# Tower loop of a vision model: the product of y moved to step 6 and two passes ahead, with x split on GpSimd

**Profile.** The page is one execution under the profiler, slowest core; times in us unless marked ns, Lnnn a source line. Parts: engine busy times, 40 slices in busy tenths (PEclk is TensorE's granted clock), DMA queues, the critical chain, the costliest instruction groups (busy, mean ns, idle before and its releaser), DMA issues.

```text
span 2818.4 us, 98364 instructions
## 1 busy us (share of the span) xinstructions
PE 2635.6 (94%) x29487; PEld 2145.0 (76%) x29487; DVE 2662.5 (94%) x5178; ACT 2564.7 (91%) x6134; POOL 1981.4 (70%) x2247
## 2 busy tenths in 40 slices
PE   1999999999999999999999999999999997857877
PEld 1888888888888888888888888888888886634444
DVE  8999999999999999999999999999999997669998
ACT  0999999999999999999999999999999995459998
POOL 0788788788788788788788888887887885512222
PEclk9999999999999999999999999999999997669999
DMA  6000000000000000000000000000000000000000
GB/s 145 10 10 10 10 10 9 10 10 9 10 10 10 10 10 10 10 10 10 10 10 10 10 10 10 10 10 10 10 9 10 10 9 2 0 1 7 7 7 8
DMA packets 150717, 34.59 MB, mean 12 GB/s; under 512 B 148299, under 2 KB 148811, under 8 KB 150567
## 3 DMA queue, kind: packets, MB, share of 16 engines
q1 hardware_dynamic: 149399, 33.69, 6.1%
q10 hardware_dynamic: 1296, 0.63, 0.1%
HBM read 9.87 MB, written 2.10 MB: 4 GB/s over the span
## 4 chain that ended last, share of the span: by engine, by line
PE 82%; issue 8%; DVE 4%; POOL 4%; ACT 1%; POOLq 0%; DMA 0%; SPq 0%; DVEq 0%; ACTq 0%
PE bank L1219 40%; PE bank L1235 28%; PE bank L1207 11%; POOL xs L576 2%; PE bank L1201 1%; DVE xmax L820 1%; PE bank L1303 1%; PE bank L1340 1%; PE bank L1310 0%; POOL xs L583 0%; POOL xs L585 0%; POOL xs L518 0%; POOL xs L537 0%; POOL ptlo L486 0%; DVE xs L1031 0%
## 5 line engine op out<-in xcount | busy, mean ns | idle before, releaser
L486 POOL TENSOR_TENSOR ptlo<-pt,pthi 128x375 f16<-128x375 f32 x1640 | 1459.6, 902 | 468.7 <-ACT pthi L615 468.6
L1219 PE MATMUL bank<-ablk,h0hi 125*128 125x150 f16 (+1 forms) x9840 | 1294.3, 239 | 0.9 <-DVE h0lo L898 0.9
L1219 PE MATMUL bank<-ablk,h0lo 125*128 125x150 f16 (+1 forms) x4920 | 1129.5, 239 | 0.0
L898 DVE SCALAR_TENSOR_TENSOR h0lo<-bank,h0hi 125x384 f16<-125x384 f32 x1640 | 907.1, 553 | 58.6 <-ACT h0hi L610 2.8
L615 ACT ACTIVATE pt<-bank 128x375 f32<-128x375 f32 x1640 | 801.8, 489 | 75.8 <-PE bank L1219 3.5
L610 ACT ACTIVATE h0hi<-bank 125x384 f16<-125x384 f32 x1640 | 831.9, 507 | 13.1 <-PE bank L1207 13.1
L1219 PEld LDWEIGHTS bank<-ablk,h0hi 125*128 125x128 f16 x9840 | 839.6, 98 | 4.3 <-DVE h0lo L898 1.2
L615 ACT ACTIVATE pthi<-bank 128x375 f16<-128x375 f32 x1640 | 802.7, 489 | 0.0
L935 DVE SCALAR_TENSOR_TENSOR q<-bank,col,abar 128x375 f32<-128x375 f32 x1230 | 740.0, 602 | 1.0 <-PE bank L1235 0.9
L1207 PEld LDWEIGHTS bank<-w0b,yt 72*128 72x128 f16 x4920 | 400.3, 100 | 226.6 <-DMA yt<-ylo 67.1
L946 DVE TENSOR_REDUCE hbar<-q 128x750 f32 (+1 forms) x615 | 568.9, 925 | 0.2
(11 more groups left out here) (232 smaller groups left out, 2204.2 us busy)
## 6 DMA issues: line engine op xcount, KB each, us to landing
yt<-yhi SPq DMA_DIRECT2D x816, 8.8 KB
yt<-ylo SPq DMA_DIRECT2D x816, 8.8 KB
xs<-in_x SPq DMA_DIRECT2D x20, 360.4 KB, 15.8
xcur<-xs SPq DMA_DIRECT2D x205, 35.2 KB, 2.1
out<-xs SPq DMA_DIRECT2D x16, 128.0 KB, 2.0
ew<-in_ew SPq DMA_DIRECT2D x3, 512.0 KB, 9.6
bn1row<-in_bn1t ACTq DMA_DIRECT2D x1, 320.0 KB, 3.4
bn2row<-in_bn2t ACTq DMA_DIRECT2D x1, 160.0 KB, 3.4
```

The costliest lines, as they stand in the source:

```text
L486: pool.tensor_tensor(ptlo[:, s % PBUF, :], pt[:, s % PBUF, :], pthi[:, s % PBUF, :], ALU.subtract)\
L898: v.scalar_tensor_tensor(h0lo[:, s % HBUF, :], bank[s % 2][0:BLOCK, 0:BLOCKS * C], 0.0, h0hi[:, s % HBUF, :], ALU.max, ALU.subtract).then_ ...
L1219: mm = pe.matmul(bank[2 + s % 2][:, c0:c0 + width], h[:, s % HBUF, b * C:(b + 1) * C], a[0:BLOCK, ABASE[b]:ABASE[b] + width], start=first, ...
```

**Timings so far.**

- median of 3 runs: 2820.88 us (2820.87 to 2822.16)
- the profiled execution: 2820.14 us, span 2818.4 us
- PE busy: 2635.6 us, 94%
- DVE busy: 2662.5 us, 94%
- ACT busy: 2564.7 us, 91%
- POOL busy: 1981.4 us, 70%
- granted TensorE clock, mean: 0.975
- chain that ended last: PE 82%, issue 8%, DVE 4%, POOL 4%

**Computes.**

```python
def _layer(x, A, W, b, g, be, m, v, relu):
    x = jnp.einsum('btvc,co->btvo', x, W)
    x = jnp.einsum('uv,btvo->btuo', A, x)
    x = x + b
    x = (x - m) * (g * jax.lax.rsqrt(v + EPS)) + be
    if relu:
        x = jax.nn.relu(x)
    return x
x = _layer(x, A, W0, b0, g0, be0, m0, v0, relu=True)    # 3 -> 128
x = _layer(x, A, W1, b1, g1, be1, m1, v1, relu=True)    # 128 -> 128
x = _layer(x, A, W2, b2, g2, be2, m2, v2, relu=False)   # 128 -> 64
return x.mean(axis=2)                                   # mean over the 75 nodes
```

**Modification.**

- y's product for a pass is made two passes ahead instead of one, at TensorE's step 6 instead of step 0. Its fp16 parts have two buffers, taken in turn, so the loops of SyncE, ScalarE and VectorE are unrolled by two.
- GpSimd scales x (at its step 1), copies it to fp16 (step 2) and makes the low part (step 4); y's product is then three fp16 matmuls instead of one fp32 matmul, in all passes but the first.
- ScalarE's high part of y moves from step 0 to step 7.
- VectorE sums the two groups that were weighed on GpSimd in one operation at step 0, where it had one each at steps 2 and 5; y's low part stands ahead of it.

```diff
-SUMS = {1: [(-1, [6, 7])], 2: [(-1, [3])], 4: [(0, [1, 2])], 5: [(0, [0])], 7: [(0, [4, 5])]}
+SUMS = {0: [(-1, AWAY)], 1: [(-1, [6, 7])], 4: [(0, [1, 2])], 7: [(0, [4, 5])]}
...
+        xscaled = sb("xscaled", [V, XCOLS])
+        xhi = sb("xhi", [V, XCOLS], F16)
+        xlo = sb("xlo", [V, XCOLS], F16)
+        yhi = sb("yhi", [XCOLS, 2, V], F16)
+        ylo = sb("ylo", [XCOLS, 2, V], F16)
...
+            def x_scale(n):
+                alone(pool, xcur_in, 16 * n + 16)
+                pool.tensor_scalar(xscaled[:, :], xcur[:, :], cols["xscale"][0:V, :], None, ALU.mult).then_inc(x_scaled, 1)
+
+            def x_high_part(n):
+                alone(pool, x_scaled, n)
+                pool.tensor_copy(xhi[:, :], xscaled[:, :]).then_inc(x_high, 1)
+
+            def x_low_part(n):
+                pool.wait_ge(x_high, n)
+                pool.tensor_tensor(xlo[:, :], xscaled[:, :], xhi[:, :], ALU.subtract).then_inc(x_low, 1)
...
                 for s in range(GROUPS):
                     if not (last and s + 1 >= GROUPS):
                         p_low_part(i * GROUPS + s + 1, s + 1)
+                    if not (last or closing):
+                        if s == 1:
+                            x_scale(i + 2)
+                        if s == 2:
+                            x_high_part(i + 2)
+                        if s == 4:
+                            x_low_part(i + 2)
                     if (s - 2) % GROUPS in AWAY and not (first and s < 2):
                         weigh_away(i if s >= 2 else i - 1, (s - 2) % GROUPS)
...
-                    if s == 0 and not last:
+                    if first and s == 0:
+                        y_high(1, 1)
+                    if s == 7 and not (last or closing):
                         act.wait_ge(yt_in[0], 64 * (i + 1))
                         act.wait_ge(yt_in[1], 64 * (i + 1))
-                        y_high(i + 1)
+                        y_high(i + 2, turn)
...
             def y_product(i):
-                pe.wait_ge(xcur_in, 16 * i + 16)
-                pe.matmul(bank[6][0:XCOLS, 0:V], xcur[:, :], at32[:, :], start=True, stop=True).then_inc(y_mm, 1)
+                if isinstance(i, int) and i == 0:
+                    pe.wait_ge(xcur_in, 16)
+                    mm = pe.matmul(bank[6][0:XCOLS, 0:V], xcur[:, :], at32[:, :], start=True, stop=True)
+                else:
+                    pe.wait_ge(x_low, i)
+                    for x, a in ((xhi, ahi), (xhi, alo), (xlo, ahi)):
+                        mm = pe.matmul(bank[6][0:XCOLS, 0:V], x[:, :], a, start=(x is xhi and a is ahi), stop=(x is xlo))
+                mm.then_inc(y_mm, 1)
...
-                    if s == 0 and not last:
-                        y_product(i + 1)
+                    if first and s == 0:
+                        y_product(1)
+                    if s == 6 and not (last or closing):
+                        pe.wait_ge(y_split, i + 2)
+                        y_product(i + 2)
```

More of the change, by code:

```diff
@@ L184, in build @@
         xcur = sb("xcur", [V, XCOLS])
-        yhi = sb("yhi", [XCOLS, V], F16)
-        ylo = sb("ylo", [XCOLS, V], F16)
+        xscaled = sb("xscaled", [V, XCOLS])
[3 more added lines that the diff above has]
+        ylo = sb("ylo", [XCOLS, 2, V], F16)
         yt = sb("yt", [YROWS, 2 * YPAD], F16)
@@ L279, in build @@
         xcur_in = sem("xcur_in")
+        s_xscale = sem("s_xscale")
+        x_scaled = sem("x_scaled")
+        x_high = sem("x_high")
+        x_low = sem("x_low")
         y_mm = sem("y_mm")
@@ L399, in build @@
                  "t", "it", "wscale", "rs", "g1", "beta1", "nbeta1", "absum", "ipyb", "ipra", "ipb", "tmp",
-                 "bm", "pbm", "wb", "pw", "k1", "z1", "isz", "gb", "pg", "sg", "isy", "sy", "p1", "p2", "pm", "pn", "pgw", "s1", "s2", "km", "kn", "kg", "kgi", "ntmp"]
+                 "bm", "pbm", "wb", "pw", "k1", "z1", "isz", "gb", "pg", "sg", "isy", "sy", "p1", "p2", "pm", "pn", "pgw", "s1", "s2", "km", "kn", "kg", "kgi", "ntmp", "px", "xscale", "sy2"]
         cols = {n: col[:, k:k + 1] for k, n in enumerate(names)}
@@ L412, in build, with load_y @@
         per = PADDED * CIN // XLOADS
-        def load_y(eng, half, parts):
+        def load_y(eng, half, turn, parts):
             for k, part in parts:
                 eng.dma_start(yt[CIN * STACK * k:CIN * STACK * (k + 1), half * YPAD:half * YPAD + GROUP],
-                              part[half * CIN * HALF:(half + 1) * CIN * HALF, :]).then_inc(yt_in[half], 16)
+                              part[half * CIN * HALF:(half + 1) * CIN * HALF, turn, :]).then_inc(yt_in[half], 16)
         high = ((0, yhi), (1, yhi))
@@ L457, in _, with iteration @@
                 sp.dma_start(w0b[r:YUSED:STACK, r * C:(r + 1) * C], w0x[:, :]).then_inc(s_w0b, 16)
-            def iteration(i, more_x=True):
+            def iteration(i, turn, more_x=True):
                 if more_x:
@@ L464, in iteration @@
                 sp.wait_ge(l0_done, i * GROUPS + GROUPS // 2)
-                load_y(sp, 0, high + low)
+                load_y(sp, 0, 1 - turn, high + low)
                 sp.wait_ge(l0_done, i * GROUPS + GROUPS)
[L467 to L471, removed]
+                load_y(sp, 1, 1 - turn, high + low)
+            with sp.Fori(0, (ITERS - 3) // 2) as j:
+                for turn in range(2):
+                    iteration(2 * j + turn, turn)
+            iteration(ITERS - 3, 0)
+            iteration(ITERS - 2, 1, more_x=False)
             with sp.Fori(0, QUADS) as j:
@@ L487, in p_low_part @@
                     .then_inc(p_low, 1)
+            def x_scale(n):
[7 more added lines that the diff above has]
+                pool.tensor_tensor(xlo[:, :], xscaled[:, :], xhi[:, :], ALU.subtract).then_inc(x_low, 1)
+            pool.wait_ge(s_xscale, 1)
+            x_scale(1)
+            x_high_part(1)
+            x_low_part(1)
             p_low_part(0, 0)
@@ L494, in weigh_away, with body @@
                 if not (isinstance(i, int) and i == 0):
-                    pool.wait_ge(away_free, (i - 1) * len(AWAY) + k + 1)
+                    pool.wait_ge(away_free, i * len(AWAY))
                 pool.tensor_tensor(qaway[:, k, :], h1away[:, :], abar[:, :, :].rearrange("p f u -> p (f u)"),
                                    ALU.mult).then_inc(away_q, 1)
-            def body(i, first=False, last=False):
+            def body(i, first=False, last=False, closing=False):
                 for s in range(GROUPS):
@@ L506, in _ @@
             body(0, first=True)
-            with pool.Fori(1, ITERS - 1) as i:
+            with pool.Fori(1, ITERS - 2) as i:
                 body(i)
+            body(ITERS - 2, closing=True)
             body(ITERS - 1, last=True)
@@ L602, in _, with y_high @@
         def _(act):
-            def y_high(i):
+            def y_high(i, turn):
                 act.wait_ge(y_mm, i + 1)
-                act.activation(yhi[:, :], bank[6][0:XCOLS, 0:V], ACT.Copy, scale=cols["sx"][0:XCOLS, :])\
+                unit = "sx" if isinstance(i, int) and i == 0 else "sy2"
+                act.activation(yhi[:, turn, :], bank[6][0:XCOLS, 0:V], ACT.Copy, scale=cols[unit][0:XCOLS, :])\
                    .then_inc(y_hi_done, 1)
@@ L632, in _ @@
             act.wait_ge(s_sx, 1)
-            y_high(0)
+            y_high(0, 0)
             act.wait_ge(y_hi_done, 1)
-            load_y(act, 0, high)
+            load_y(act, 0, 0, high)
             act.wait_ge(y_split, 1)
-            load_y(act, 0, low)
-            load_y(act, 1, high + low)
+            load_y(act, 0, 0, low)
+            load_y(act, 1, 0, high + low)
             act.wait_ge(s_set, 1)
@@ L643, in _, with body @@
             h0_high(2, 2)
-            def body(i, first=False, last=False):
+            def body(i, turn, first=False, last=False, closing=False):
                 for s in range(GROUPS):
@@ L659, in body @@
                         p_copy(G + 1, s + 1)
[L661 to L664, removed]
+            body(0, 0, first=True)
+            with act.Fori(0, (ITERS - 3) // 2) as j:
+                for turn in range(2):
+                    body(2 * j + 1 + turn, 1 - turn)
+            body(ITERS - 2, 1, closing=True)
+            body(ITERS - 1, 0, last=True)
             away = hbar[:, :].rearrange("p (i f) -> p i f", f=STEP)[:, :, AWAY[1] * FRAMES:(AWAY[1] + 1) * FRAMES]
@@ L860, in _ @@
             v.wait_ge(y_hi_done, 1)
-            v.scalar_tensor_tensor(ylo[:, :], bank[6][0:XCOLS, 0:V], c["sx"][0:XCOLS, :], yhi[:, :],
+            v.scalar_tensor_tensor(ylo[:, 0, :], bank[6][0:XCOLS, 0:V], c["sx"][0:XCOLS, :], yhi[:, 0, :],
                                    ALU.mult, ALU.subtract).then_inc(y_split, 1)
@@ L867, in _ @@
             link(v.tensor_scalar(c["isa"], c["pra"], 1.0 / ATOP, None, ALU.mult))
+            power_of_two(c["px"], top[:, 0:1])
+            link(v.reciprocal(c["xscale"], c["px"]))
+            link(v.tensor_scalar(c["xscale"], c["xscale"], HTOP, None, ALU.mult))
```

(32 more changed lines are left out.)

**Predicted.** The prediction took TensorE's unbroken chain in the tower loop as the limit. A wait of 0.83 us at step 6 in each of 203 passes adds 170 us to 2820.88, giving 2992 us, slower, range 2925 to 3045.

**Outcome.** Run time went up by 7.1%.

The changed kernel took 3020.36 us (median; 3018.02 to 3021.5) against 2820.88 us before: a ratio of 1.0705, 95% interval 1.0687 to 1.0724. That is 199.5 us, or 0.98 us in each of the 203 passes that hold a product of y at step 6.

The account below looks back on a forecast made before the run.

Parts of the forecast that it names:

- The mechanism: At TensorE's step 6: y's product waits for x's low part, which ends GpSimd's pauseless run from step 2 on; +170 us.
- The copy to fp16, estimated at 0.25 us: On GpSimd, x's high part in the middle of its unbroken run: 0.25 us, from 609 ns for 512 columns.
- x's low part, estimated at 0.40: On GpSimd, at the end of its unbroken run: a subtract of 120 columns, 0.40 us.
- The size of the delay: At TensorE's step 6: reached at 1011.13, product started at about 1011.96, 0.83 us late in each of 203 passes.
- Moving the product changes nothing: On TensorE: y's three fp16 products cost about what the fp32 one cost, 0.17 us, so moving it changes nothing.
- The wait for the transfer at step 5: At TensorE's l0 of step 5: a wait of 0.11 us for y's transfer, which disappears inside the new wait.
- a delay of about 0.1 us from VectorE's bunched work: VectorE's work bunched at steps 7, 0 and 1 may hold TensorE 0.1 us, mostly swallowed by the new wait.
- the 0.2 us that were forecast: On VectorE: the single sum of ScalarE's two groups saves it some 0.2 us.

**Why the prediction was right, and which of its terms were off.**

**The main cause.** The change made the kernel 199.5 us slower (2820.88 to 3020.36 us) because TensorE's step 6 now begins with a product that waits, in the same pass, for the last of three operations on GpSimd, and that one stands at the end of GpSimd's longest unbroken run. In the changed kernel x's low part ended at 1010.68, and TensorE, done with step 5, stood for 0.59 us before it (0.94 us on the side of the weight loads; 0.76 us in the mean, from start to start of its products). Two changes of order show it, with GpSimd's and VectorE's work left in full: with TensorE's product one step later the kernel took 2863.6 us, and with x's low part one place earlier on GpSimd 2865.0 us. Either takes away some 156 us, 0.77 us a pass. With no parts of x at all (an fp32 product at step 6) it took 2848.7 us. So GpSimd's added work as such, where TensorE doesn't wait for it in the same step, is not what cost the 156 us.

**The mechanism was forecast as it happened.** The prediction said that GpSimd, from the low part of group 3 on, has no pause in which the new operations could hide, and that TensorE would arrive before x's low part. From the start of group 3's low part to y's product it reckoned 1011.96 - 1007.65 = 4.31 us; the changed kernel shows 1010.82 - 1006.52 = 4.30 us. The copy to fp16, estimated at 0.25 us, took 0.28; x's low part, estimated at 0.40, took 0.41. GpSimd's subtract took 409 ns for 120 columns and 899 for 375, which makes 1.9 ns for each column more. The Trainium skill, "GPSIMD Engine Reference", section 3.1, has GpSimd's add of two fp32 inputs at 4497 ns for 2048 columns; this case's two durations carried on to 2048 columns would make 4.1 us, an estimate, a little less than the page's figure (here with an fp16 output).

**The size of the delay was set too low, 0.83 instead of 0.98 us a pass.** The sum took the moment at which TensorE reaches step 6 from the chain of waits (1011.13), and the moment at which GpSimd is done from the timeline. The timeline of the kernel before has the l0 of step 6 earlier:

```profile
1010.97 0.33 PE L1207 MATMUL bank<-w0b,yt 72*128 72x128 f16 x3
```

On one scale: from group 3's low part to that l0 it was 1010.97 - 1007.65 = 3.32 us before and 1010.98 - 1006.52 = 4.46 us after; 1.14 more, less the 0.17 of the fp32 product that left step 0, makes 0.97, and 0.98 was measured. That 0.15 us a pass is the difference between the 170 us of the prediction and the 199.5 us.

**x's scaling was left without a price, and delayed nothing that can be seen.** It took 0.58 us, and lay in a pause of GpSimd's. The low part behind it started 0.09 us after ScalarE's copy was done (1006.43 to 1006.52), where the kernel before shows 0.07 (1007.58 to 1007.65).

**"Moving the product changes nothing" was wrong taken by itself.** The fp32 product moved to step 6, with no operation of x's on GpSimd, took 2848.7 us: 28.9 us, 0.14 us a pass, over the kernel before. VectorE's joint sum isn't the reason: alone it changed nothing (2819.3 against 2819.8 us), and with the sums put back beside the moved product the time stayed at 2850.1 us. The reason is a ring, a circle of waits over several engines that comes back to its own start one pass later, and it is closed in the kernel before already: TensorE's l0 of step 7, ScalarE's and VectorE's run up to y's low part at step 0, four issues of SyncE and a landing, TensorE's l0 of step 5, and so on to step 7. The timelines of the kernel before have it so (TensorE's l0 of step 7, of the next step 5 and of the next step 7; VectorE; SyncE):

```profile
1012.31 0.33 PE L1207 MATMUL bank<-w0b,yt 72*128 72x128 f16 x3
...
1020.66 0.34 PE L1207 MATMUL bank<-w0b,yt 72*128 72x128 f16 x3
...
1023.41 0.33 PE L1207 MATMUL bank<-w0b,yt 72*128 72x128 f16 x3
```

```profile
1013.36 0.56 DVE L898 SCALAR_TENSOR_TENSOR h0lo<-bank,h0hi 125x384 f16<-125x384 f32 x1
...
1015.65 0.29 DVE L893 SCALAR_TENSOR_TENSOR ylo<-bank,col,yhi 120x75 f16<-120x75 f32 x1
```

```profile
1016.06 1.60 SPq L417 DMA_DIRECT2D yt<-yhi  x2
1017.70 1.57 SPq L417 DMA_DIRECT2D yt<-ylo  x2
```

That is 1.05 us to VectorE, 2.29 to y's low part, 0.41 to the first issue, 4.60 to the l0 of step 5 and 2.75 to that of step 7, 11.10 us in all, and a pass is 11.10 us. The wait for the transfer at step 5, which the prediction priced at 0.11 us, is this ring seen from TensorE. At step 0 y's product lay outside it; at step 6 its 0.17 us lie inside. In the mean over the passes, 0.07 us of TensorE's wait for GpSimd's low part at step 5 went away in return, and SyncE's first issue came 0.50 instead of 0.41 us after y's low part in every other pass, 0.04 us a pass: 0.17 - 0.07 + 0.04 = 0.14 us. (That SyncE's delay comes from its loop, which was unrolled by two, is likely, but no run shows it alone.) When VectorE made y's low part at step 7 already, the ring opened, no wait for the transfer was left, and the time fell by 23.8 us to 2824.9 us; waits for VectorE stayed, and the last 5.4 us weren't taken apart. From the start of the last issue to its landing it was 2.08 us. The Trainium skill, "DMA: Bandwidth & Descriptors", section "Anatomy of one DMA — SWDGE (gpsimd) path", has a fixed share of about 2.0 us; it says so of transfers issued by GpSimd, and this case's 2.08 us, issued by SyncE, come near it.

**In the changed kernel that second loss lies under the first.** The prediction had the wait of 0.11 us for the transfer at step 5 and a delay of about 0.1 us from VectorE's bunched work swallowed by the new wait. So it was, though neither was gone. In the mean over the passes of the changed kernel TensorE waits 0.17 us at step 2 for VectorE's weighing, where it didn't wait before, 0.16 us for the transfer (0.11 before) and 0.10 us for GpSimd's low part at step 5 (0.07 before). These 0.17 + 0.05 + 0.03 us more, with the stop of 0.76 us at y's product, make up, but for 0.02 us of rounding and of the shorter product, the 0.99 us by which its passes are longer (12.09 against 11.10 us); and yet the way from GpSimd's run to the product is 4.30 us, as reckoned without them. By this reading TensorE would only have stood longer at y's product without these waits. That the changed kernel would not gain from its sums put back follows from this reading; it wasn't tried. The joint sum saved VectorE less than the 0.2 us that were forecast, about 0.12 us a pass (2661.2 us busy with the sums put back, 2637.4 with the joint sum, both with the fp32 product at step 6).

**What stayed when the stop was gone.** With the product at step 7, or x's low part one place earlier, some 44 us over the kernel before were left (43.8 with the product at step 7), in passes of 11.32 us. 28.9 us of them are those of the fp32 product at step 6, whose passes are 11.23 us. The rest, about 15 us, comes with GpSimd's three operations: with x's low part one place earlier, TensorE waits 0.10 us a pass for GpSimd's low part at step 5, where it doesn't wait with the fp32 product, and the three fp16 matmuls give back 0.03 us. With the product at step 7 the same wait is 0.24 us, and where the ring gives part of it back wasn't taken apart. That the two shares simply add up is argued, not measured apart.

**What to carry to other kernels.**

Before an operation is put into an engine's pauses, look where in the pass the pauses are and who waits for the result first: GpSimd was idle for 30% of the time, but had none of it from the low part of group 3 to that of group 5. When a consumer must wait for a producer of the same pass, one place in either program can be worth more than the whole work: here 156 us for one line, where GpSimd's work of 1.27 us a pass stayed in full. A product that is "the same length, only elsewhere" can still cost its length, if it moves into a ring of waits that is closed; here the small wait for the transfer in every pass was the sign of it. And a deadline and an arrival are to be read from one and the same view.

**What the hardware showed unasked.**

For the same 75 partitions and 120 columns, GpSimd took 280 ns for a cast of fp32 to fp16, 409 ns for a subtract of two inputs with fp16 output and 583 ns for a multiplication by a scalar per partition with fp32 output. So one of the two operations with a single tensor input was the slowest of the three. The Trainium skill, "GPSIMD Engine Reference", section 4.1, has operations of two inputs about 2x slower than on VectorE and those of one input at roughly line rate; by that the subtract would be the slowest, and here it isn't: the measurement decides. Why the multiplication is so slow no run here tells.
